# Gate of the last sequence: own part ahead in banks of its own, two closing operations, sums of states by group

## The diff under test

In the last sequence alone: the sum over the two past states is made for each group as soon as it is divided. The products of the gate's own half, Wg_own with oT, are issued ahead of the transposes of the sums, into two score banks that are free by then, and the past half adds to them there, so that each half of the columns has its bank and its tanh. x is loaded early into a tile of its own, g stays on chip. VectorE makes g*oT and x + g*oT after group 2, g*rT and their difference and sum after rT, and two operations follow the tanh.

```diff
-        def sum_contexts(e, ops, i):
-            e.wait_ge(emptied["ctx past"], 4)
-            halves = ctx_past[:].rearrange("p s g q w d -> p (s g q) w d")
-            ops.tensor_tensor(ctx_sum.rearrange("p s (g d) -> p (s g) d", d=D), halves[:, :, 0, :], halves[:, :, 1, :], ALU.add).then_inc(rsum_done, 1)
+        def sum_contexts(e, ops, n):
+            e.wait_ge(emptied["ctx past"], n + 1)
+            ops.tensor_tensor(ctx_sum[:, :, 32 * n:32 * n + 32].rearrange("p s (q d) -> p s q d", d=D), ctx_past[:, :, n, :, 0, :],
+                              ctx_past[:, :, n, :, 1, :], ALU.add).then_inc(rsum_done, 1)
...
+                elif name == "load late" and i == BATCH - 1:
+                    sp.wait_ge(split_steps["k"], 4 * BATCH)
+                    src = xT[i:i + 1]
+                    sp.dma_start(last_x[:], src.rearrange("o p s -> p (o s)")).then_inc(late_loaded, 16)
...
# TensorE
                 elif kind == "rctxT":
-                    pe.wait_ge(rsum_done, 1)
+                    pe.wait_ge(emptied["o"], 2 * i + 2)
+                    pe.wait_ge(exp_done, TILES * (LAST + 1))
+                    for h in range(2):
+                        half = columns_of("gate", h)
+                        nc.tensor.matmul(MX[h][:, half], Wg_own, oT[o_buffer(i)][:, half], start=True, stop=False)
+                    pe.wait_ge(rsum_done, 4)
...
+                elif kind == "gate" and i == BATCH - 1:
+                    last = nc.tensor.matmul(MX[n][:, columns], Wg_past, rT[:, columns], start=False, stop=True)
...
# ScalarE
+                if kind == "gate" and i == BATCH - 1:
+                    all_parts = nth(name, i)
+                    Zc = MX[n][:, columns]
...
# VectorE
-                    if name == "ctx past 3" and last_sequence:
-                        sum_contexts(dve, nc.vector, i)
+                    sum_contexts(dve, nc.vector, n)
+                    if n == 2:
+                        dve.wait_ge(emptied["o"], 2 * i + 2)
+                        dve.wait_ge(emptied["ffn y"], 2 * i + 2)
+                        dve.wait_ge(split_steps["q"], 4 * i + 4)
+                        nc.vector.tensor_tensor(last_go[:], g_new[:], oT[o_buffer(i)][:], ALU.mult).then_inc(last_steps, 1)
+                        dve.wait_ge(late_loaded, 32 * i + 16)
+                        dve.wait_ge(last_steps, 1)
+                        nc.vector.tensor_tensor(last_x[:], last_go[:], last_x[:], ALU.add).then_inc(last_steps, 1)
                 elif kind == "rctxT" and last_sequence:
-                    mix(dve, nc.vector, i)
+                    rT_made(dve, i)
+                    dve.wait_ge(out_made, i)
+                    dve.wait_ge(split_steps["rq"], 4 * i + 4)
+                    nc.vector.tensor_tensor(last_gr[:], g_new[:], rT[:], ALU.mult).then_inc(last_steps, 1)
+                    dve.wait_ge(last_steps, 3)
+                    nc.vector.tensor_tensor(diff, last_gr[:], last_go[:], ALU.subtract).then_inc(last_steps, 1)
+                    nc.vector.tensor_tensor(both, last_gr[:], last_x[:], ALU.add).then_inc(last_steps, 1)
                 elif kind == "gate" and last_sequence and n == 1:
-                    gate_product(dve, nc.vector, i)
+                    dve.wait_ge(emptied["gate"], 2 * i + 2)
+                    dve.wait_ge(last_steps, 5)
+                    nc.vector.tensor_tensor(diff, tanh_g[:], diff, ALU.mult).then_inc(last_steps, 1)
+                    dve.wait_ge(last_steps, 6)
+                    nc.vector.tensor_tensor(diff, diff, both, ALU.add).then_inc(out_made, 1)
```

More of the change, by code:

```diff
@@ L281, in last_slots @@
                     ("keep past 1", L - 2), ("sums past 0", L - 2), ("turn past 0", L - 2), ("keep past 2", L - 2),
-                    ("max past 0", L - 1), ("store g", L), ("stack rq", L)), {3: ("own", L), 11: ("past 0", L - 2)}),
+                    ("max past 0", L - 1), ("stack rq", L)), {3: ("own", L), 11: ("past 0", L - 2)}),
         Slot(("past", L - 1), ("past", L),
@@ L293, in last_slots @@
              listed(("max past 1", L), ("norm past", L - 1), ("mix", L - 1), ("gated", L - 1)),
-             listed(("keep past 3", L - 1), ("sums past 1", L - 1), ("turn past 1", L - 1), ("max past 1", L),
-                    ("store out", L - 1), ("load late", L)), {3: ("past 1", L - 1)}),
+             listed(("load late", L), ("keep past 3", L - 1), ("sums past 1", L - 1), ("turn past 1", L - 1), ("max past 1", L),
+                    ("store out", L - 1)), {3: ("past 1", L - 1)}),
         Slot(None, None, numbered((L, {1: "ctx past 3", 3: "rctxT", 4: "gate"})),
@@ L384, in build @@
         diff, both = inv_past[:, 0, :], inv_past[:, 1, :]
+        last_x, last_go, last_gr = flat["k"], flat["q"], flat["rq"]
         tanh_f = sb("tanh_f", [128, S], F32)
@@ L456, in build @@
         gated_steps = sem("gated_steps")
+        last_steps = sem("last_steps")
         g_stored = sem("g_stored")
@@ L600, in task @@
                     dst = out[i:i + 1]
-                    sp.dma_start(dst.rearrange("o p s -> p (o s)"), x_late[:]).then_inc(out_stored, 16)
+                    sp.dma_start(dst.rearrange("o p s -> p (o s)"), x_late[:] if i < BATCH - 1 else diff).then_inc(out_stored, 16)
                 elif name.startswith("keep"):
@@ L659, in _ @@
             sp.wait_ge(out_stored, 16 * BATCH)
-            sp.wait_ge(g_stored, 16 * BATCH)
+            sp.wait_ge(g_stored, 16 * (BATCH - 1))
         @block.tensor
```

## The program it belongs to

```python
xn = _layernorm(x)
output = _lin(_merge_heads(softmax(q k^T * SCALE) v), Wo, bo)
recursive_output = _merge_heads(softmax(rq rk^T * SCALE) rv).mean(axis=0)   # mean over 2 past states
gate = sigmoid(_lin(concatenate([output, recursive_output]), Wg, bg))
s = output * (1.0 - gate) + recursive_output * gate
g = silu(_L0_ffn_ref(xn, ...))
x = x + s * g
```

## The kernel as it stood

| what | value |
|---|---|
| median of 3 runs | 1525.8 us (1522.11 to 1527.08) |
| the profiled execution, its own time | 1524.13 us |
| its span in the profile | 1522.3 us |
| TensorE matmul busy | 1460.6 us, 96% |
| VectorE busy | 1375.8 us, 90% |
| ScalarE busy | 1260.8 us, 83% |
| GpSimd busy | 622.7 us, 41% |
| mean granted TensorE clock | 0.997 |

### Profiler output for the unedited kernel

How to read it: one execution, slowest core, us unless ns; L and a number is a source line. 1 busy time by engine, 2 the same in 40 slices (tenths; PEclk the granted TensorE clock), 3 DMA queues, 4 the chain that set the end, 5 groups by cost and what they waited for, 6 DMA issues and landing times.

```text
span 1522.3 us, 28193 instructions
## 1 busy us (share of the span) xinstructions
PE 1460.6 (96%) x9680; PEld 433.2 (28%) x9680; DVE 1375.8 (90%) x2366; ACT 1260.8 (83%) x2587; POOL 622.7 (41%) x896
## 2 busy tenths in 40 slices
PE   7999999999999999999999999999999999999886
PEld 6522222222222222222222222222222222322222
DVE  7899999899999989999999999989999999999972
ACT  4488888888888888888888888888888889888886
POOL 5552405244444335444344445335444364311322
PEclk9999999999999999999999999999999999999998
DMA  6322433243424333252343424333252344213320
GB/s 143 72 50 67 108 90 85 82 92 85 105 69 106 91 89 76 81 105 79 94 100 85 93 68 109 89 87 81 79 111 76 94 97 109 59 38 86 86 75 30
DMA packets 128589, 130.09 MB, mean 85 GB/s; under 512 B 37057, under 2 KB 96577, under 8 KB 128449
## 3 DMA queue, kind: packets, MB, share of 16 engines
q1 hardware_dynamic: 128448, 128.31, 34.8%
HBM read 39.72 MB, written 34.01 MB: 48 GB/s over the span
## 4 chain that ended last, share of the span: by engine, by line
PE 72%; DVE 21%; ACT 3%; issue 2%; POOL 1%; DMA 0%; ACTq 0%; SPq 0%; DVEq 0%; POOLq 0%
PE CT L823 28%; PE MX L784 26%; DVE top_past L979 10%; DVE top_own L979 8%; PE Z L764 3%; PE Z L759 2%; ACT probs L869 2%; PE Z L761 1%; PE Z L756 1%; PE Z L750 1%; PE Z L752 1%; PE Z L736 1%; PE Z L739 1%; DVE hT L1022 1%; PE SC L806 1%
## 5 line engine op out<-in xcount | busy, mean ns | idle before, releaser
L869 ACT ACTIVATE probs<-SC 128x512 f32<-128x512 f32 x2024 | 1099.0, 604 | 171.3 <-PE SC L806 167.5
L979 DVE TENSOR_REDUCE top_own<-MX 128x1 f32<-128x512 f32 x1000 | 626.2, 683 | 63.3 <-PE MX L784 61.1
L979 DVE TENSOR_REDUCE top_past<-MX 128x2 f32<-128x512 f32 x1024 | 639.7, 684 | 38.1 <-PE MX L784 28.4
L784 PE MATMUL MX<-stack_k,stack_q 64*128 64x512 bf16 x1000 | 309.1, 382 | 12.1 <-DVE top_own L979 8.7
L806 PE MATMUL SC<-stack_q,stack_k 64*128 64x512 bf16 x1024 | 318.1, 382 | 0.3
L784 PE MATMUL MX<-stack_rk,stack_rq 64*128 64x512 bf16 x960 | 295.7, 382 | 9.6 <-DVE top_past L979 8.3
L806 PE MATMUL SC<-stack_rq,stack_rk 64*128 64x512 bf16 x960 | 300.0, 382 | 0.2
L823 PE MATMUL CT<-probs,past_values 128*32 128x512 f32 x2048 | 272.7, 605 | 7.6 <-ACT probs L869 4.8
L823 PE MATMUL CT<-probs,values 128*32 128x512 f32 x2048 | 272.7, 605 | 1.0
L784 PEld LDWEIGHTS MX<-stack_k,stack_q 64*128 64x128 bf16 x1000 | 61.0, 93 | 301.3 <-DVE top_own L979 273.3
L1127 POOL CAST top_parts_own<-top_own 128x32 bf16<-128x32 f32 x32 | 6.8, 212 | 339.5 <-DVE top_own L979 339.4
(11 more groups left out here) (148 smaller groups left out, 1425.9 us busy)
## 6 DMA issues: line engine op xcount, KB each, us to landing
u_d<-U SPq DMA_DIRECT2D x92, 256.0 KB, 3.2
stack_q<-parts_q SPq DMA_DIRECT2D x128, 128.0 KB, 3.2
stack_k<-parts_k SPq DMA_DIRECT2D x128, 128.0 KB, 3.3
stack_rq<-parts_rq SPq DMA_DIRECT2D x120, 128.0 KB, 3.3
ctx_past<-u_d SPq DMA_DIRECT2D x60, 128.0 KB
inv_past<-inv_d SPq DMA_DIRECT2D x60, 128.0 KB
x_in<-x SPq DMA_DIRECT2D x16, 256.0 KB, 3.6
g_d<-g_new SPq DMA_DIRECT2D x16, 256.0 KB, 3.7
```

The source lines that it names most:

```text
L784: nc.tensor.matmul((MX[BANK[n]] if wide is None else (MX + SC)[wide])[:], qs[rows, pos, st * 128:(st + 1) * 128], ks[rows, pos, :], start= ...
L869: nc.scalar.activation(probs[:, beat % PBUF, u, :], (SC[BANK[n]] if wide is None else all_banks[wide])[:], ACT.Exp, scale=SCALE).then_inc( ...
L979: nc.vector.tensor_reduce(top[kind][:, half, :, u % 2, c, st], (MX[BANK[n]] if maxima_bank(s, n) is None else (MX + SC)[maxima_bank(s, n)] ...
```

## Forecast, written ahead of the run

TensorE, VectorE and ScalarE together bound the long middle; the change acts on the serial tail. Its savings, 0.4 + 2.1 + 1.5 = 4.0 us, stood behind a forecast of 1521.5 us, 4.3 us less, range 1518.9 to 1523.8.

## Measured

About level: a run takes 0.21% less time than it did.

| what | value |
|---|---|
| kernel before, median of 8 runs | 1524.21 us (1521.90 to 1527.08) |
| changed kernel, median of 8 runs | 1521.08 us (1520.54 to 1521.60) |
| ratio, 95% interval | 0.9979 [0.9969, 0.9988] |
| profiled execution, its own time and span | 1521.32 us, 1519.5 us |
| mean granted TensorE clock | 0.998 |

What follows compares the result with a forecast made beforehand.

Steps and rivals of the forecast that it cites:

- the sum of 4.0 us: Serial tail behind the last exponential: 0.4 us from sums, 2.1 from the gate, 1.5 from closing operations.
- the earlier sum: Sum of states ahead of the transposes: one group takes 0.3 us, not 0.70, so transposes start 0.4 us earlier.
- the gate's products: From the gate's first product to the first closing operation: two products move ahead, 4.73 us becomes 2.6, saving 2.1 us.
- the closing: Last operations of the kernel: two in place of four, saving 1.5 us.
- if the early products held the clock: Tail: transposes and gate halve, VectorE's three operations become the limit, some 1.2 us more are saved.
- if they came too late: Tail: clock falls before the early products, they take 2 us, transposes wait until about 1510.8, only 3 us saved.
- What is shortened on it is saved in full: Chain behind the last exponential: every step waits for the one before, so any shortening there is saved in full.
- VectorE beside the gate: Behind the sums: VectorE's three operations, 0.7 us each, fit just inside the gate's 2.6 us.
- The other side: Full middle: more waits, smaller VectorE operations and shifted transfers cost more than the tail gives, about 1527.5 us; slower 0.04.

## Afterwards

### Why the time fell by 3.1 us, and what the prediction had right and wrong

The main cause: the serial end of the last sequence, from the last copy of states to the last operation, is 5.1 us shorter in the trace (12.51 to 7.41 us). With the clock counted first, 2.25 us of that is TensorE's clock, which the products moved ahead keep up, and 2.85 us is work moved ahead or taken away. Counted in the other order, the early products with their clock are worth 2.9 us and all the rest of the change 2.2.

The forecast of 1521.5 us lay 0.4 us above the measured 1521.08, and that is in part luck. It took 4.3 us off a starting time of 1525.8 us, the median of three runs. Eight runs gave 1524.21 us, 1.6 us lower, and the saving came out 1.2 us smaller than forecast, so the two errors nearly cancel. The 4.3 us is also 0.3 more than the sum of 4.0 us behind it, and no row gives a reason for that.

**The three savings.** The prediction gave the earlier sum 0.4 us, the gate's products 2.1 us and the closing 1.5 us, 4.0 us together, all counted at the low clock. The first and the last were measured at 0.40 and 1.52 us. The gate, from rT to the first closing operation, gave 2.71 us, and the transposes of the sums, which the sum of 4.0 us left at their old length, 0.46 us. So the sum was low by 1.1 us.

**The clock.** The prediction left this open: if the early products held the clock, 1.2 us more, if they came too late, 1 us less. They held it, and it gave that 1.1 us, of the 1.2 named. In the trace of before the granted clock fell to 0.50 at about 1510 us, after more than a microsecond with no work on TensorE; the transposes of the sums then took 1.12 us and the four products 3.77. In the changed kernel TensorE was busy for 0.84 us of the microsecond in which VectorE divides and sums, the clock stayed at 1.00, and the transposes took 0.66 us. With the early products only added to the kernel before, their result unused, the end shrank from 12.51 to 10.26 us. With the own products put back behind rT in the changed kernel it grew from 7.41 to 10.31 us and the low clock was back. The Trainium skill, TensorE: Matmul & The Clock Gate, section on HAM oscillation, tells of a kernel whose bursts of products are shorter than the waits for DMA between them, so that TensorE drops to half its clock again and again, and advises an order of the loop that leaves no such waits. The traces agree in kind, with 1.12 us against 0.66 for the same four transposes, but here the fall came in a wait of 1.64 us, where that page tells of waits of 3 to 5 us.

**The step that failed.** "What is shortened on it is saved in full" holds for the end of the kernel in the traces, which saved 5.1 us, but it was carried over to the time of the kernel as it stood: the median moved by 3.1 us, and by 3.2 when measured again. Two things lie between.

First, executions of the kernel before differ by some 5 us, and their median moves with the runs drawn: 1524.21 us of 8, 1525.66 of 26 and 1524.63 of 21. By the means the kernels lie 3.4 us apart in the first comparison (1524.42 and 1521.00 us) and 3.9 us in the second (1525.13 and 1521.23 us). Of the 47 executions in the two larger sets, 19 have a mean granted clock of 0.997 or above and take 1522.28 to 1524.63 us; the other 28, at 0.996 or below, take 1524.53 to 1527.24. The traced execution, with the fall at its end and none at its start, took 1524.13 us at 0.997, as the faster ones do. So the division is not one by the fall at the end, and no run shows how often that fall comes.

Second, the traced start of the changed kernel lost 2.2 us: its first copy of contexts came at 86.0 us in place of 83.8. 0.9 us of that was lost by the first score products (23.50 us in place of 22.61), behind opening products that took 7.01 us in place of 5.72. The other 1.3 us came with a fall of the clock to 0.50 at 24.3 us: from the first scores to the first copy it is 61.2 us in the three traces in which the clock holds there and 62.5 us in the five in which it falls. With twelve fillers in the gap ahead of that fall the clock held, and the changed kernel took 1519.22 us. The same fall stands in the kernel before with the early products added, whose start is that of the kernel before, so it is not the change's own. Whether it, or the slow opening, comes more often with the change is open: all four traces with the changed end and no added fillers have the fall, and the only trace of the unchanged kernel does not.

How the difference between the 5.1 us of the traces and the 3.1 to 3.9 us of the times divides between the two ends stays open.

**VectorE beside the gate.** The prediction let VectorE's three operations fit just inside the gate's time in the likeliest case and be the limit if the clock held. The clock held, and they were: with the old arithmetic put back the closing started 1.78 us after rT and not 2.16. The shorter closing so has a net worth of 1.15 us (8.56 us against 7.41 for the end), not 1.5.

**The other side.** The feared disturbance of the full middle by more waits and shifted transfers didn't come: from the first to the last copy of contexts it is 1423.6 us before (83.8 to 1507.4) and 1423.7 after (86.0 to 1509.7).

### What to carry to other kernels

In a serial tail, move products that need nothing new into the time in which another engine works: they leave the path, and they may keep TensorE at its full clock for those that follow. Price a tail at both levels of the clock, and ask of each level which engine ends last, for at the full clock the limit can pass to VectorE. Before a saving read from two traces is promised for the median, compare both traces at an early landmark, as their starts may differ by nearly as much as the change is worth, and look at the spread of the kernel's executions: the median of the kernel before moved here by 1.5 us between sets of runs.

### What the runs showed of the hardware

One sum of a group took four times as long as the other three. The timeline of the changed kernel (start us, length us, engine, line, operation):

```profile
1506.49 0.42 DVE L1024 TENSOR_TENSOR ctx_past<-Z,recip 128x256 f32<-128x256 f32 x1
...
1506.66 1.28 POOL L523 TENSOR_TENSOR x_late<-inv_past,x_late 128x512 f32<-128x512 f32 x1
...
1506.95 1.13 DVE L502 TENSOR_TENSOR inv_own<-ctx_past 128x128 f32<-128x128 f32 x1
...
1511.87 0.29 DVE L502 TENSOR_TENSOR inv_own<-ctx_past 128x128 f32<-128x128 f32 x1
```

The 128x128 add took 1.13 us beside a GpSimd add of 1.28 us and ended 0.14 us behind it; the other three, with GpSimd at rest, took 0.29 us. The other four traces with sums by group have the same outlier (1.12 to 1.14 us). The division just ahead of it, which reads one of its inputs from PSUM, overlapped the GpSimd add by 0.25 us and kept its 0.42 us. The outlier lies off the path, as the last copy came later. The Trainium skill, GPSIMD Engine Reference, section Specifications, says that GpSimd's interfaces to SBUF are shared with VectorE and contend when a VectorE instruction reads two SBUF inputs. The trace agrees with its 1.13 us against 0.29, though no run here took the GpSimd operation away.

The clock did not answer to the length of TensorE's wait alone: at the start it fell in the kernel before with the early products added, behind a wait of 2.48 us, and held in the unchanged kernel's trace, behind a wait of 2.48 us at the same place. A fall there cost 1.3 us of the time, 62.5 us in place of 61.2 from the first scores to the first copy.
